# Context attention in a twelve-stage program: sums inverted by ScalarE and another order on TensorE in the eight-head core, a core that turns probabilities in the one-head stage

**Profile.** The page is one execution under the profiler, slowest core; times in us unless marked ns, Lnnn a source line. Parts: engine busy times, 40 slices in busy tenths (PEclk is TensorE's granted clock), DMA queues, the critical chain, the costliest instruction groups (busy, mean ns, idle before and its releaser), DMA issues. The chain is left out here.

```text
span 3671.2 us, 39110 instructions
## 1 busy us (share of the span) xinstructions
PE 2485.6 (68%) x13923; PEld 1592.2 (43%) x13923; DVE 1814.9 (49%) x4540; ACT 920.2 (25%) x1695; POOL 880.5 (24%) x829
## 2 busy tenths in 40 slices
PE   6787399797777437266744655777767766687665
PEld 3535288454343226124422324556645644254222
DVE  4634100456455312337456674455545445365887
ACT  0222122102304102020422323333323332312323
POOL 1100100310000330520000016666666610100342
PEclk9998599799988669578975687788878887899777
DMA  6300245140031146322010023111111110000000
GB/s 155 110 9 18 77 172 185 56 91 12 14 73 24 55 142 196 109 62 45 19 63 0 0 84 85 49 51 48 47 47 50 50 35 0 23 1 1 0 0 23
DMA packets 116664, 209.34 MB, mean 57 GB/s; under 512 B 38438, under 2 KB 67878, under 8 KB 112912
## 3 DMA queue, kind: packets, MB, share of 16 engines
q1 hardware_dynamic: 63344, 102.69, 10.4%
q0 software_dynamic: 53152, 104.45, 9.6%
HBM read 240.40 MB, written 49.09 MB: 79 GB/s over the span
## 5 line engine op out<-in xcount | busy, mean ns | idle before, releaser
L2632 POOL DMA_INDIRECT L2f_G<-in_L2f_table,L2f_idx x512 | 522.7, 1021 | 331.6 <-issue 150.0
L2689 PE MATMUL psum<-L2f_G,L2f_diag 128*128 128x256 f32 x1024 | 311.9, 469 | 199.8 <-ACT L2f_diag L2759 101.9
L2689 PEld LDWEIGHTS psum<-L2f_G,L2f_diag 128*128 128x128 f32 x1024 | 241.6, 241 | 267.5 <-issue 112.3
L2867 DVE CUSTOM_DVE_ANT_0 L2f_junk<-L2f_G,L2f_X 128x256 bf16<-128x256 f32 x512 | 184.6, 421 | 52.3 <-remote 31.4
L2759 ACT ACTIVATE L2f_diag<-const,L2f_actd 128x128 f32<-128x128 f32 x528 | 161.2, 388 | 59.9 <-issue 29.4
L1588 PE MATMUL psum<-L3f_h,weights 128*128 128x512 f32 x128 | 101.4, 945 | 73.3 <-DVE L3f_h L1637 73.3
L953 PE MATMUL psum<-constb 128*128 128x256 bf16 x512 | 82.2, 286 | 95.1 <-ACT L2a_PT L1116 24.3
L2666 PE MATMUL psum<-xT,L2f_mw 128*128 128x256 f32 x512 | 121.7, 381 | 0.0
L2322 POOL DMA_INDIRECT slots_x<-L1f_rows,L1f_put x64 | 61.6, 963 | 246.2 <-ACT L1f_rows L2364 227.0
L1432 PE MATMUL psum<-L0f_xeT,L0f_we 128*128 128x256 f32 x480 | 108.6, 385 | 0.9 <-DVE L0f_xeT L1467 0.9
L2886 DVE TENSOR_TENSOR L2f_acc<-psum,xT 128x256 f32<-128x256 f32 x16 | 6.8, 425 | 206.4 <-remote 152.6
(11 more groups left out here) (669 smaller groups left out, 5343.4 us busy)
## 6 DMA issues: line engine op xcount, KB each, us to landing
L1f_we<-in_L1f_w SPq DMA_DIRECT2D x32, 384.0 KB, 3.5
slots_x<-zeros POOLq DMA_DIRECT2D x16, 512.0 KB, 11.6
L1f_xe<-slots_x SPq DMA_DIRECT2D x32, 256.0 KB, 3.6
slots_y<-L1f_ye SPq DMA_DIRECT2D x32, 256.0 KB, 2.2
L2f_G<-in_L2f_table,L2f_idx POOLq DMA_INDIRECT x512
L2x_wb<-in_L2x_w SPq DMA_DIRECT2D x1, 4096.0 KB, 12.0
L0f_xe<-slots_x SPq DMA_DIRECT2D x15, 256.0 KB, 8.7
slots_y<-L0f_ye SPq DMA_DIRECT2D x15, 256.0 KB, 8.8
```

The source lines that it names most:

```text
L2632: nc.gpsimd.indirect_dma_start(out=G[:, h, k, :], out_offset=None, in_=ins["L2f_table"], in_offset=bass.IndirectOffsetOnAxis(ap=IDX[:, t, ...
L2689: mm = nc.tensor.matmul(ps[:, MIX_BANK + t % 2, 0:D], diag[:, i % 2, k, :], row[:, D:2 * D], start=(h == 0 and k == 0), stop=(h == HEADS - ...
L2867: e = V.tensor_tensor_reduce(out=junk[:, k, :], in0=row[:, 0:D], in1=X[:, t % 3, :], scale=1.0, scalar=0.0, op0=ALU.mult, op1=ALU.add, acc ...
```

**Old kernel.**

| what | value |
| --- | --- |
| time, median of 3 runs | 3664.04 us (3652.55 to 3674.04) |
| time of the profiled execution, its span | 3673.28 us, 3671.2 us |
| busy share of the span: TensorE, VectorE, ScalarE, GpSimd | 68%, 49%, 25%, 24% |
| mean granted clock of TensorE | 0.823 |
| attention core of L0x, from its memset to the end of its last scaling | 276.06 to 322.53 us |
| attention core of L3x, likewise | 3237.11 to 3350.42 us |
| L3x, 3250 to 3345 us: TensorE busy, VectorE busy, granted clock | 74.72 of 95 us, 74.61 us, 0.98 |
| L0x, 286 to 322 us: TensorE busy, VectorE busy, granted clock | 24.64 of 36 us, 19.02 us, 0.89 |
| GpSimd copy 128x512, another stage | 624 ns |

**Task.**

```python
# L0x, one head of 256, no output projection
query = image_features @ Wq + bq            # 8 x 256 x 256
key   = text_features @ Wk + bk             # 8 x 120 x 256
value = text_features @ Wv + bv
weights  = softmax(query @ key.T * 256 ** -0.5, axis=-1)
attended = weights @ value
# L3x, eight heads of 64
q = (x @ Wq).reshape(B, Sq, 8, 64).transpose(0, 2, 1, 3)
k, v = the same of context @ Wk, context @ Wv
scores = einsum('bhid,bhjd->bhij', q, k) * 64 ** -0.5
out = einsum('bhij,bhjd->bhid', softmax(scores, axis=-1), v)
out = out.transpose(0, 2, 1, 3).reshape(B, Sq, 512) @ Wo + bo
# around each stage
x = layernorm(x + stage(x))
```

**Modification.** In the eight-head core ScalarE computes exp(-ln(sum)) in two passes from the sum bank, and VectorE refines it by one Newton step in the scaling, in three passes; the reciprocal is gone. TensorE's order becomes turned scores of u, turned maxima of u+1, scores of u+2, value products of u-1. VectorE's order is as it was. A table with both Ln and Exp is loaded at the start of the block.

The one-head core is replaced. It works by sequence. GpSimd copies the queries and keys of a sequence to a double buffer; the scores are made once, with the queries on the partitions; ScalarE takes the exponential with the maximum as bias and sums its rows by the accumulator; TensorE turns the probabilities (128x120, two of them), VectorE copies them out, TensorE makes the value products with the queries on the partitions, VectorE scales them by the inverse of the 128x2 sums, TensorE turns the result back, and ScalarE copies it to AT. The loop of each engine is a hardware loop over pairs of sequences, the last pair written out. For L0x the constants are NH = 1, U = 1, UP = 2, G = 2, CT = 2, nkc = 120; branches it does not take are cut below.

```diff
-                    scores(0)
-                    maxima(0)
-                    scores(1)
-                    for u in range(NU):
-                        turned_scores(u)
-                        if u:
-                            values(u - 1)
-                        if u + 1 < NU:
-                            maxima(u + 1)
-                        if u + 2 < NU:
-                            scores(u + 2)
-                    values(NU - 1)
...
-                    def divide(u):
-                        dve.wait_ge(s["av_done"].sem, s["av_done"].at(u + 1))
-                        link(nc.vector.reciprocal(DN[:, :], ps[:, 6, :]))
-                        r, b, parts = units[u][0]
-                        if wide:
-                            out = AT[:, :, b * SEQ:(b + 2) * SEQ]
-                            total = DN[:, :].unsqueeze(1).broadcast_to([P, DH, 2 * SEQ])
-                            nc.vector.tensor_tensor(out, ps[:, 4:6, :], total, ALU.mult).then_inc(s["at_done"].sem, 1)
-                        else:
-                            g = parts[0][1]
-                            out = AT[:, g:g + 2, b * SEQ:(b + 1) * SEQ]
...
-            units = [[(0, 2 * u, [(slice(0, P), 0), (slice(0, P), 1)]), (2, 2 * u + 1, [(slice(0, P), 0), (slice(0, P), 1)])]
-                     for u in range(B // 2)]
...
+            with ExitStack() as part:
+                Qc = sb("Qc", [P, 2, G, SEQ], F32, part)
+                Kc = sb("Kc", [P, 2, G, KTOK], F32, part)
+                Pr = sb("Pr", [P, 2, NH, SC], F32, part)
+                PT = sb("PT", [P, 2, NH, NS, P], F32, part)
+                mx = sb("mx", [P, 2, NH, 2], F32, part)
+                nm = sb("nm", [P, 2, NH, 2], F32, part)
+                rs = sb("rs", [P, 2, 2, heads], F32, part)
+                rr = sb("rr", [P, 2, 2, heads], F32, part)
+                A = sb("A", [P, 2, DV], F32, part)
...
+                        with pool.Fori(0, B // 2) as n:
+                            for h in range(2):
+                                b = 2 * n + h
+                                pool.wait_ge(s["scores"].sem, s["scores"].at((h - 1) * U, n, UP))
+                                nc.gpsimd.tensor_copy(Qc[:, h, :, :], Q[:, :, bass.ds(b * SEQ, SEQ)])
+                                last = nc.gpsimd.tensor_copy(Kc[:, h, :, :], K[:, :, bass.ds(b * KTOK, KTOK)])
+                                last.then_inc(s["xs_ready"].sem, 1)
...
+                        def scores(m, h, u, v):
+                            if u == 0:
+                                pe.wait_ge(s["xs_ready"].sem, s["xs_ready"].at(h + 1, m, 2))
+                            for i in range(NH):
+                                bank = 2 * (v % 2) + i
+                                for qt in range(2):
...
+                                    for g in range(G) if wide else (head_rows(u, i)[1],):
+                                        rows = slice(0, P) if wide else head_rows(u, i)[2]
+                                        mm = nc.tensor.matmul(ps[:, bank, first[qt]:first[qt] + k1 - k0],
+                                                              Qc[rows, h, g, qt * P:qt * P + P], Kc[rows, h, g, k0:k1],
+                                                              start=not wide or g == 0,
+                                                              stop=not wide or g == G - 1, skip_group_check=True)
+                            mm.then_inc(s["scores"].sem, 1)
+                        def turn(n, h, u, v):
+                            pe.wait_ge(s["probs"].sem, s["probs"].at(v + 1, n, UP))
+                            pe.wait_ge(s["evac_a"].sem, s["evac_a"].at(v, n, UP))
...
+                            for i, qt, col, vt, slot in blocks():
+                                mm = nc.tensor.transpose(ps[0:KN, 4 + i, slot * P:slot * P + P],
+                                                         Pr[:, v % 2, i, first[qt] + col:first[qt] + col + KN], c.ident[:, :])
+                            mm.then_inc(s["turned"].sem, 1)
+                        def mix_values(n, h, u, v):
+                            if u == 0:
+                                pe.wait_ge(s["at_evac"].sem, s["at_evac"].at(h, n, 2))
+                            pe.wait_ge(s["evac_a"].sem, s["evac_a"].at(v + 1, n, UP))
...
+                            for i, qt, col, vt, slot in blocks():
+                                hh = 0 if wide else 2 * u + i
+                                tl = tiles(qt)
+                                mm = nc.tensor.matmul(ps[:, 6 + qt, hh * hd:(hh + 1) * hd], PT[0:KN, v % 2, i, slot, :],
+                                                      V[0:KN, bass.ds((2 * n + h) * VT + vt, 1), hh * hd:(hh + 1) * hd]
+                                                      .rearrange("p a d -> p (a d)"),
+                                                      start=(vt == tl[0][1]), stop=(vt == tl[-1][1]))
+                            mm.then_inc(s["mixed"].sem, 1)
+                        def outputs(n, h):
+                            pe.wait_ge(s["normed"].sem, s["normed"].at(2 * h + 2, n, 4))
+                            for qt in range(2):
+                                for t in range(CT):
+                                    mm = nc.tensor.transpose(ps[:, 6 + t // 2, (t % 2) * SEQ + qt * P:(t % 2) * SEQ + qt * P + P],
+                                                             A[:, qt, t * P:(t + 1) * P], c.ident[:, :])
+                            mm.then_inc(s["at_ready"].sem, 1)
+                        def body(n):
+                            for h, u, v in pair_units():
+                                turn(n, h, u, v)
+                                nxt = later(n, v, 2)
+                                if nxt:
+                                    scores(*nxt)
+                                mix_values(n, h, u, v)
+                                if u == U - 1:
+                                    outputs(n, h)
+                        scores(0, 0, 0, 0)
+                        scores(0, 1 // U, 1 % U, 1)
+                        loop(pe, body)
...
+                        def exps(m, h, u, v):
+                            act.wait_ge(s["negmax"].sem, s["negmax"].at(v + 1, m, UP))
+                            act.wait_ge(s["turned"].sem, s["turned"].at(v - 1, m, UP))
+                            for i in range(NH):
+                                for qt in range(2):
+                                    at = slice(first[qt], first[qt] + width[qt])
+                                    hh = 0 if wide else 2 * u + i
+                                    e = nc.scalar.activation(Pr[:, v % 2, i, at], ps[:, 2 * (v % 2) + i, at], ACT.Exp,
+                                                             bias=nm[:, v % 2, i, qt:qt + 1], scale=scale,
+                                                             accum_out=rs[:, h, qt, hh:hh + 1])
+                            e.then_inc(s["probs"].sem, 1)
+                        def body(n):
+                            for h, u, v in pair_units():
+                                nxt = later(n, v, 1)
+                                if nxt:
+                                    exps(*nxt)
...
+                                if u == U - 1:
+                                    b = 2 * n + h
+                                    act.wait_ge(s["at_ready"].sem, s["at_ready"].at(h + 1, n, 2))
+                                    at = ps[:, 6:6 + CT // 2, :].rearrange("p n (t q) -> p (n t) q", q=SEQ)
...
+                                        e = nc.scalar.copy(AT[:, :, bass.ds(b * SEQ, SEQ)], at)
+                                    e.then_inc(s["at_evac"].sem, 1)
+                        exps(0, 0, 0, 0)
+                        loop(act, body)
...
+                        def negmax(m, h, u, v):
+                            dve.wait_ge(s["scores"].sem, s["scores"].at(v + 1, m, UP))
+                            k = 2 * (v % 2)
...
+                                e = nc.vector.tensor_reduce(mx[:, v % 2, :, :], ps[:, k:k + NH, 0:SC]
+                                                            .rearrange("p h (q n) -> p h q n", n=nkc), AX.X, ALU.max)
+                            e.then_inc(s["maxed"].sem, 1)
+                            dve.wait_ge(s["maxed"].sem, s["maxed"].at(v + 1, m, UP))
+                            nc.vector.tensor_scalar(nm[:, v % 2, :, :], mx[:, v % 2, :, :], -scale, None, ALU.mult)\
+                                .then_inc(s["negmax"].sem, 1)
+                        def body(n):
+                            for h, u, v in pair_units():
+                                dve.wait_ge(s["turned"].sem, s["turned"].at(v + 1, n, UP))
+                                dve.wait_ge(s["mixed"].sem, s["mixed"].at(v - 1, n, UP))
+                                nc.vector.tensor_copy(PT[0:KN, v % 2, 0, :, :], ps[0:KN, 4, 0:NS * P]
```

(140 more changed lines are left out.)

144 lines of the change are left out of this document (added).

**Predicted.** The prediction took the eight-head core's loop, lengthened by maxima and scores ahead of the value products, as deciding: +31 us there, less 10 in the one-head core, gives +21 and 3685 us, range 3660 to 3715.

**Effect.**

| | before | after |
| --- | --- | --- |
| time, median of 14 runs | 3672.78 us (3652.55 to 3687.92) | 3695.5 us (3680.38 to 3705.89) |
| span of the profiled execution | 3671.2 us | 3683.7 us |
| one-head core, first copy or memset to the end of the last scaling or copy | 46.47 us | 34.84 us |
| eight-head core, memset to the end of the last scaling | 113.31 us | 146.04 us |

A forecast was written before the change was run, and what follows sets the result against it.

The forecast's parts named there:

- That the loop grows by maximum, transposes and scores: Eight-head core: maximum (1.2 us), transposes and scores (1.5) join the value-product loop, taking a turn from 6.21 to about 8.5 us.
- That ScalarE's inversion with three vector passes is a little shorter than the reciprocal: Eight-head core: two ScalarE and three VectorE passes take about 3.6 us with hand-overs, against 4.1 before.
- The loop's length at full clock: Eight-head core: products 2.0, inversion 1.45, division 2.25, maximum 1.2, transposes and scores 1.5, wake-ups 0.1: about 8.5 us.
- The low clock: Eight-head core: clock falling to half in new idle stretches of 2.5 us would add some 30 us more, outside the sum.
- +31: Eight-head core: 2.3 us more in each of 14 turns, 32 us, less 1 us at the end.
- The one-head core: First layer: 46.5 us falls to 33 at full clock, saving 13; at half clock saving 2; 10 taken.
- The low clock that had taken 3 us off the forecast: One-head core: at half clock eight products take 3.75 us and the saving is 2 us, not 13; 10 taken.
- The rival that came nearest: One-head core saves 20 us at 2.7 a sequence; eight-head loop overlaps, costing only 10: 3654 us; no separate chance given.

**Why the prediction was right.**

The change made the kernel slower by 22.7 us (3672.78 to 3695.5 us, ratio 1.0063, interval 1.0045 to 1.0081); 3685 us had been forecast, as +21 on a median of 3664.04 us from three runs. Over 14 runs the kernel before took 3672.78 us, which is 8.7 of the 10.5 us by which 3695.5 lies above the forecast. The main cause is an order on two engines. In the eight-head core TensorE was made to take the turned maxima of unit u+1 and the scores of u+2 ahead of the value products of u-1, while VectorE kept the maximum of u+1 behind the division of u-2, which needs the value products of u-2. So the maximum, the transposes and the scores entered the loop from one value product to the next, and TensorE waited for a maximum 14 times, 36.2 us in all (once and 1.3 us before). A turn, the distance between two scalings of that core, went from 6.21 us to 8.00, and to 9.65 where the clock fell. With VectorE's maximum moved ahead of the division, and nothing else changed, a turn took 5.57 us and the kernel 3659.55 us, 0.9949 of the time before (0.9928 to 0.997). The mechanism was forecast rightly; that the sum came within 2 us of the measured difference (+21 against +22.7) was in part luck, as misses in it cancelled.

Point by point:

- **That the loop grows by maximum, transposes and scores: right.** With TensorE's old order put back, and ScalarE's inversion kept, turns were 6.21 us and the kernel 3671.02 us (ratio 0.9978, 0.995 to 1.0006). The forecast calls this core the third layer's; it is the fourth's.
- **That ScalarE's inversion with three vector passes is a little shorter than the reciprocal (3.6 us against 4.1): right.** From the end of the value products and sums (1.99 us) to the next ones it is 3.58 us, read with the maximum moved ahead (turns of 5.57), against 4.22 with the reciprocal (turns of 6.21). With the reciprocal put back under the new order a turn took 10.21 us, part of it at the low clock, instead of 8.00 or 9.65, and the kernel 3726.89 us (ratio 1.0115, 1.0067 to 1.0163).
- **The loop's length at full clock, forecast as 8.5 us: too long by 0.5.** Value products with sums measured 1.99, inversion 1.29, vector passes 2.06, maximum 1.20, transposes and scores 1.46 us, each with its hand-over. The inversion had been given 1.45 and the passes 2.25, and 0.1 for wake-ups was added on top.
- **The low clock: mis-sized.** It stood outside the sum, as a risk of about 30 us, and came to less than half of that. It came in 7 of 13 turns and cost 1.65 us each, 11.5 us. The idle stretches of TensorE before it were 2.7 us (2.5 had been forecast), and the clock fell not in them but in the matmuls behind them.
- **These two misses cancelled, by luck.** Between the first and the last scaling the core grew by 32.0 us: 1.79 us in each of thirteen turns is 23.2, the clock with one turn of 8.23 adds 11.8, and the last two turns give 3.1 back. +31 had been forecast for the core, as 32 from fourteen turns less 1 at the end, with nothing for the clock.
- **The one-head core, forecast to give 10 (13 at full clock): near, again by two misses.** It gave 11.6 us, at a granted clock of 0.99. A sequence took 3.63 to 3.87 us and not 3.5: its value products took 1.09 us where 0.6 had been put, and the scores, 0.88 us to the start of the value products, stand between the turn and these on TensorE, where the forecast had the copy (0.5 forecast, 0.42 measured). The low clock that had taken 3 us off the forecast did not come in this execution; in three others with the same core it took 2 us. With this core alone the kernel was 12.7 us faster than before (ratio 0.9964, 0.9938 to 0.9991).
- **The rival that came nearest** said that the eight-head loop would overlap and cost only 10 us. It would have needed VectorE to take the maximum early; VectorE instead idled about 3.2 us in a turn with the scores ready.

**What to carry to other kernels.**

When work is moved forward on one engine, look at where its inputs stand in the program of the engine that makes them. A stage that was off the loop joins it if its input is queued behind something that waits for the work that was moved back; here that cost 1.79 us a turn, and a change of order on the other engine, its maxima taken one unit earlier, turned the loss into a gain of 0.65. Sum the loop once at full clock and once with the matmuls behind the new idle stretch at the low clock, and count the second as likely: here it came in 7 turns of 13.

**What the runs showed of the hardware.**

- VectorE's reciprocal of 128x512 from PSUM takes 3.36 us, nearly five times a multiplication of the same size (0.69 us). ScalarE's Ln and Exp over it take 0.60 and 0.63 us.
- The clock fell in the matmuls behind idle stretches of TensorE of 2.7 us (in 7 turns of 13, where a turn without the fall takes 8.00) and of 3.33 us in a turn of 10.21 (in every one of 12). It held in loops with idle stretches of 0.24 us (turns of 5.57) and 1.08 us (turns of 6.21).
- The length of the idle stretch alone does not decide it: the last value products of the eight-head core ran wholly or partly at the low clock in five of six profiles, after 3.62 to 4.27 us of idle, and at full clock in the sixth, the changed kernel's, after 3.62 us.
- In the one-head core TensorE idled 1.05 us in each sequence of 3.63 to 3.87 us, and the clock held there; only the first scores of the core met the low clock, in three of five profiles, for 2 us.
